# State sums moved from VectorE to ScalarE and an accumulating DMA, with the decays in SBUF

## The edit

Of the four token tiles of each state, one stays with VectorE. The other three are scaled by ScalarE into `weighed` in SBUF, and one DMA for each state, issued by GpSimd, adds them to `xs`. GpSimd waits for the DMA of the state before ahead of each. The decays go to four tiles in SBUF, `h_tok` gets four PSUM banks, `h` three buffers; `dbx` keeps two. The value product V runs as one float32 product instead of three products of float32r parts, so the rounding on ScalarE and the subtraction on GpSimd go. Softplus is one activation over a whole chunk instead of Abs, Relu, Exp, Ln and an addition on GpSimd. The rows of B are loaded one state at a time instead of two, and the offsets of the timetable change.

```diff
-BG = 2
+BG = 1
+H_DEEP = 3
+DBX_DEEP = 2
+DEC_DEEP = 4
+TOK_DEEP = 4
+W_DEEP = 2
...
-AHEAD = 1
-SUM_LATER = 4
+AHEAD = 3
+TURN_LATER = 6
+SUM_LATER = 7
+WEIGH_LATER = 7
+BEGUN_LATER = 3
...
+ON_VECTOR = 1
+WEIGHED = TT - ON_VECTOR
...
+        dec = sb("dec", [P, DEC_DEEP, T])
+        weighed = sb("weighed", [P, W_DEEP, WEIGHED, D])
...
-        dec = ps("dec", [P, 2, 512])
-        h_tok = ps("h_tok", [P, 2, 512])
+        h_tok = ps("h_tok", [P, TOK_DEEP, 512])
...
+            def accumulate(j, m):
+
+                k = N * j + m
+                pool.wait_ge(weighed_done, WEIGHED * (k + 1))
+                if k > 0:
+                    pool.wait_ge(landed, 16 * k)
+                pool.dma_start(xs[:, j % RING, ON_VECTOR:TT], weighed[:, k % W_DEEP], accum_op=ALU.add).then_inc(landed, 16)
...
-                act.activation(dec[:, unit % 2], dt[:, j % 2, g], ACT.Exp,
+                act.activation(dec[:, unit % DEC_DEEP], dt[:, j % 2, g], ACT.Exp,
                                scale=neg_a[:, g, n:n + 1]).then_inc(dec_ready, 1)
...
+            def weigh(it, j, unit):
+
+                m, t = divmod(unit, TT)
+                k = N * j + m
...
+                act.wait_ge(h_turned, N * TT * j + unit + 1)
+                if k >= W_DEEP:
+                    act.wait_ge(landed, 16 * (k - W_DEEP + 1))
+                act.activation(weighed[:, k % W_DEEP, t - ON_VECTOR], h_tok[:, unit % TOK_DEEP], ACT.Copy,
+                               scale=bc_tok[:, j % 2, t, N + m:N + m + 1]).then_inc(weighed_done, 1)
+
+            def step_sizes(it, j):
+
+                for g in range(DG):
+                    act.wait_ge(*read_through(it, j, "D", g))
+                act.activation(dt[:, j % 2], dt[:, j % 2], ACT.Softplus).then_inc(dt_ready, 1)
...
-                dve.tensor_tensor_scan(h[:, n % 2, g], dec[:, unit % 2], dbx[:, n % 2, g],
+                dve.tensor_tensor_scan(h[:, (N * j + n) % H_DEEP, g], dec[:, unit % DEC_DEEP],
+                                       dbx[:, (N * j + n) % DBX_DEEP, g],
                                        0.0 if j % PER_BATCH == 0 else state[:, n, g:g + 1],
                                        ALU.mult, ALU.add).then_inc(scanned, 1)
...
-                    if phase >= SUM_LATER and it.has(1):
-                        sum_column(it, it.i - 1, phase - SUM_LATER)
-                    if phase < SUM_LATER and it.has(2):
-                        sum_column(it, it.i - 2, phase - SUM_LATER + PHASES)
+                    if on_vector(phase - SUM_LATER):
+                        if phase >= SUM_LATER and it.has(1):
+                            sum_column(it, it.i - 1, phase - SUM_LATER)
+                        if phase < SUM_LATER and it.has(2):
+                            sum_column(it, it.i - 2, phase - SUM_LATER + PHASES)
...
-                    return ((key_low if part == 1 else key_high)[:, c, cols].bitcast(F32R),
-                            (w_v_low if part == 2 else w_v_high)[:, c].bitcast(F32R))
+                    return key[:, c, cols], w_v[:, c]
```

More of the change, by code:

```diff
@@ L6 @@
 F32 = mybir.dt.float32
-F32R = mybir.dt.float32r
 ALU = mybir.AluOpType
@@ L20 @@
 RING = 4
-BG = 2
+BG = 1
[4 more added lines that the diff above has]
+W_DEEP = 2
 PER_BATCH = 4
 WEIGHTS_LOADED = 16 * 11
-AHEAD = 1
-SUM_LATER = 4
+AHEAD = 3
[3 more added lines that the diff above has]
+BEGUN_LATER = 3
+STORE_AT = 5
+LOAD_AT = 6
+LN_LATER = 11
 PHASES = 4 * N
@@ L31, in some @@
     return [(piece, k, lag) for k in ks]
-ORDER = (some("K1", 0, 3) + some("R1", 0, 0, 1, 2, 3)
-         + some("T2", 2, 0) + some("V1", 0, 0) + some("T2", 2, 1) + some("V1", 0, 1) + some("T2", 2, 2)
-         + some("V1", 0, 2) + some("T2", 2, 3) + some("V1", 0, 3)
+ORDER = (some("K1", 0, 0, 1, 2, 3) + some("R1", 0, 0, 1, 2, 3)
+         + some("V1", 0, 0) + some("T2", 2, 0) + some("V1", 0, 1) + some("T2", 2, 1) + some("V1", 0, 2)
+         + some("T2", 2, 2, 3) + some("V1", 0, 3)
          + some("K2", 2, 0, 1, 2, 3)
@@ L44, with on_vector, read_of @@
          + some("T1", -1, 0) + some("V2", 2, 0) + some("T1", -1, 1) + some("V2", 2, 1)
[L45 to L55, removed]
+         + some("T1", -1, 2) + some("V2", 2, 2) + some("T1", -1, 3) + some("V2", 2, 3))
+PE_COST = {"T": 0.8, "Z": 0.5, "C": 0.3}
+PE_STEPS = {"T": 1, "Z": 1, "K": DG, "R": DG, "V": DG, "P": DG, "C": 1, "D": 1}
+ACT_STEPS = {"T": 2, "Z": 1, "K": 2, "R": 1, "V": 0, "P": 2, "C": 1, "D": 1}
+LATER = dict(T=0, Z=1, K=1, R=1, V=0, P=1, C=0, D=1, mix=1)
+SOFTPLUS_LATER = 2
+STATS_SLOT = 10
 KIND = {"1": 0, "2": 1, "Z": 2}
 LAGS = range(-1, 4)
+ON_VECTOR = 1
+WEIGHED = TT - ON_VECTOR
+def on_vector(unit):
+    return unit % TT < ON_VECTOR
+def read_of(unit):
+    m, t = divmod(unit, TT)
+    return ON_VECTOR * m + t + 1 if on_vector(unit) else WEIGHED * m + t - ON_VECTOR + 1
 def timetable():
@@ L68, in timetable @@
     pool = [[] for _ in range(N)]
-    begun_at, filled_at, read_at, split_at, normed_at = {}, {}, {}, {}, {}
+    begun_at, filled_at, read_at, normed_at = {}, {}, {}, {}
     steps = [(lag, p, k, s) for p, k, lag in ORDER for s in range(PE_STEPS[p[0]])]
@@ L85, in give_pool @@
     def give_pool(at, what, k):
-        slot = at // 4 + 1
+        slot = at // 4 + DBX_DEEP - 1
         pool[slot % N].append((slot // N, what, k, 0))
-        return 4 * slot - 1
+        return 4 * (slot - DBX_DEEP + 2) - 1
     for p, k in in_turn:
@@ L94, in timetable @@
         read_at[p, k] = at
-        if p == "D":
-            at = place(act, at + 1, "E", k, 0)
         if (p, k) == ("D", DG - 1):
-            at += LOGARITHMS
+            at += SOFTPLUS_LATER
             act[at % PHASES].insert(0, (at // PHASES, "L", 0, 0))
-            give_pool(at, "dt", 0)
-        if p[0] == "K":
-            split_at[p, k] = give_pool(at, "K" + p[1], k)
     for p, k in in_turn:
@@ L109, in timetable @@
             read_at[p, k] = give_pool(at, "A" + p[1], k)
-    for kind, at in (("2", 2 * PHASES + SUM_LATER), ("Z", read_at["V1", TT - 1] + 1), ("1", -PHASES + 4 * STATS_SLOT)):
+    for kind, at in (("2", 2 * PHASES + LN_LATER), ("Z", read_at["V1", TT - 1] + 1), ("1", -PHASES + 4 * STATS_SLOT)):
         for s in range(TT + 1):
@@ L118, in timetable, with check_order @@
         normed_at[kind] = at
-    check_order(begun_at, filled_at, read_at, split_at, normed_at)
+    check_order(begun_at, filled_at, read_at, normed_at)
     return pe, act, dve, pool
-def check_order(begun_at, filled_at, read_at, split_at, normed_at):
+def check_order(begun_at, filled_at, read_at, normed_at):
     for piece in ("T1", "T2", "Z"):
@@ L132, in check_order @@
         assert begun_at["K" + which, 0] > max(read_at["T" + which, g] for g in range(DG)), ("K", which)
-        assert begun_at["V" + which, 0] > max(split_at["K" + which, g] for g in range(DG)), ("V", which)
+        assert begun_at["V" + which, 0] > max(read_at["K" + which, g] for g in range(DG)), ("V", which)
     assert begun_at["P", 0] > max(read_at["Z", g] for g in range(DG))
@@ L186, in macaron_kernel @@
         w_k = sb("w_k", [P, DG, D])
-        w_v_high = sb("w_v_high", [P, DG, D])
-        w_v_low = sb("w_v_low", [P, DG, D])
+        w_v = sb("w_v", [P, DG, D])
         w_x = sb("w_x", [P, DG, PROJ])
@@ L206, in macaron_kernel @@
         carry = sb("carry", [P, 2, 2, DG])
-        relu = sb("relu", [P, DG, T])
-        key_high = sb("key_high", [P, DG, T])
-        key_low = sb("key_low", [P, DG, T])
+        key = sb("key", [P, DG, T])
         gate = sb("gate", [P, TT, D])
@@ L218, in macaron_kernel @@
         b_all = sb("b_all", [P, 2, BG, T])
-        dbx = sb("dbx", [P, 2, DG, T])
-        h = sb("h", [P, 2, DG, T])
-        w_v_raw = h[:, 0]
+        dbx = sb("dbx", [P, DBX_DEEP, DG, T])
+        h = sb("h", [P, H_DEEP, DG, T])
+        dec = sb("dec", [P, DEC_DEEP, T])
+        weighed = sb("weighed", [P, W_DEEP, WEIGHED, D])
         state = sb("state", [P, N, DG])
@@ L229, in macaron_kernel @@
         ring = ps("ring", [P, RING, 512])
-        dec = ps("dec", [P, 2, 512])
-        h_tok = ps("h_tok", [P, 2, 512])
+        h_tok = ps("h_tok", [P, TOK_DEEP, 512])
         weights_in = sem("weights_in")
         consts = sem("consts")
-        v_scaled = sem("v_scaled")
-        v_high = sem("v_high")
         a_exp = sem("a_exp")
@@ L250, in macaron_kernel @@
         squared = sem("squared")
-        rounded = sem("rounded")
-        key_split = sem("key_split")
         x_added = sem("x_added")
-        exp_done = sem("exp_done")
-        log_done = sem("log_done")
         dt_ready = sem("dt_ready")
@@ L263, in macaron_kernel @@
         summed = sem("summed")
+        weighed_done = sem("weighed_done")
+        landed = sem("landed")
         def after(value):
@@ L307, in _ @@
             for dst, src in ((eye[:], ident), (mu[:, 0], mu_r), (mu[:, 1], mu_k), (b_x[:], xp_b),
-                             (neg_a[:], a_log), (w_k[:], wk_t), (w_r[:], wr_t), (w_v_raw, wv_t), (w_x[:], xp_t),
```

(130 more changed lines are left out.)

## What the kernel has to compute

```python
def ffn(x):                       # W_r, W_k, W_v: 512 x 512
    x_prev = shift_by_one_token(x)
    xr = mu_r * x + (1 - mu_r) * x_prev
    xk = mu_k * x + (1 - mu_k) * x_prev
    r = sigmoid(xr @ W_r.T)
    return r * (square(relu(xk @ W_k.T)) @ W_v.T)

def ssm(x):                       # rank 64, N = 16 states
    dt_r, B, C = split(x @ x_proj_w.T + x_proj_b, [64, 80])
    dt = softplus(dt_r @ dt_proj_w.T + dt_proj_b)
    dA = exp(dt[..., None] * -exp(A_log))
    dBX = (dt * x)[..., None] * B[:, :, None, :]
    h = scan over tokens: h[t] = dA[t] * h[t-1] + dBX[t]
    return sum over n of h[..., n] * C[..., n]

x = x + 0.5 * ffn(layernorm(x))
x = x + ssm(layernorm(x))
x = x + 0.5 * ffn(layernorm(x))
```

## The kernel as it stood

| quantity | value |
|---|---|
| time, median of 3 | 4,675.17 us |
| the profiled execution: its time / its span | 4,672.72 us / 4,670.9 us |
| granted TensorE clock, mean | 0.965 |
| ScalarE waiting before the decays | 1,394.8 us, nearly all for a scan |
| VectorE busy between 2,000 and 2,584 us | 582.57 of 584 us |
| DMA, share of 16 engines' span (main queue) | 12.7% |

### Its profile

One profiled execution on the slowest core, in us unless ns is written; L12 is line 12 of the kernel. 1 busy time (PEld: TensorE's weight loads), 2 busy tenths in 40 slices (PEclk: granted clock), 3 DMA queues, 4 the chain that ended last, 5 costly groups with the idle time before them and its releaser, 6 DMA issues. The chain is left out here.

```text
span 4670.9 us, 53883 instructions
## 1 busy us (share of the span) xinstructions
PE 4037.4 (86%) x17664; PEld 2493.5 (53%) x17664; DVE 4481.1 (96%) x5729; ACT 2974.2 (64%) x4899; POOL 3508.6 (75%) x2188
## 2 busy tenths in 40 slices
PE   5788988988998888988988988988988988988866
PEld 3455555555555555555555555555555555555544
DVE  1899999999999999999999999999999999999995
ACT  3566766666766666766666766666766666766653
POOL 2777777787887777887787877777877777877773
PEclk8799999999999999999999999999999999999978
DMA  1011110111110111110111110111110111110110
GB/s 67 28 41 46 50 48 30 50 49 47 51 51 28 50 46 50 50 50 29 50 46 50 50 46 33 50 46 50 51 46 32 50 46 51 50 46 33 41 41 23
DMA packets 73304, 209.42 MB, mean 45 GB/s; under 512 B 6273, under 2 KB 6529, under 8 KB 72642
## 3 DMA queue, kind: packets, MB, share of 16 engines
q1 hardware_dynamic: 73026, 205.98, 12.7%
HBM read 171.35 MB, written 34.60 MB: 44 GB/s over the span
## 5 line engine op out<-in xcount | busy, mean ns | idle before, releaser
L434 POOL TENSOR_TENSOR dbx<-u,b_all 128x2048 f32<-128x2048 f32 x512 | 2332.8, 4556 | 0.1
L471 ACT ACTIVATE dec<-dt,neg_a 128x512 f32<-128x512 f32 x2048 | 1416.8, 692 | 1394.8 <-DVE h L602 1373.3
L602 DVE TENSOR_TENSOR_SCAN h<-dec,state,dbx 128x512 f32<-128x512 f32 x1536 | 1957.4, 1274 | 5.8 <-POOL dbx L434 5.0
L703 PEld LDWEIGHTS h_tok<-eye,h 128*128 128x128 f32 x8192 | 1013.0, 144 | 1415.4 <-DVE h L602 644.7
L703 PE MATMUL h_tok<-eye,h 128*128 128x128 f32 x8192 | 1293.7, 282 | 472.6 <-DVE h L602 401.1
L618 DVE SCALAR_TENSOR_TENSOR xs<-h_tok,bc_tok,xs 128x512 f32<-128x512 f32 x2048 | 1493.0, 729 | 10.7 <-PE h_tok L703 10.0
L753 PE MATMUL ring<-mixed,w_k 128*128 128x512 f32 x2048 | 1007.1, 606 | 39.2 <-DVE mixed L652 39.2
L753 PE MATMUL ring<-w_r,mixed 128*128 128x512 f32 x2048 | 993.6, 594 | 0.0
L602 DVE TENSOR_TENSOR_SCAN h<-dec,dbx 128x512 f32<-128x512 f32 x512 | 621.7, 1215 | 14.3 <-ACT dec L471 12.6
L392 POOL TENSOR_TENSOR xs<-xs,gated 128x512 f32<-128x512 f32 x256 | 326.9, 1283 | 333.6 <-DVE gated L666 330.4
L753 PEld LDWEIGHTS ring<-mixed,w_k 128*128 128x128 f32 x2048 | 351.7, 195 | 261.8 <-issue 259.1
(11 more groups left out here) (54 smaller groups left out, 3017.3 us busy)
## 6 DMA issues: line engine op xcount, KB each, us to landing
b_all<-scratch_b SPq DMA_DIRECT2D x256, 512.0 KB, 3.7
xs<-in_x SPq DMA_DIRECT2D x32, 1024.0 KB, 5.3
out_y<-xs SPq DMA_DIRECT2D x32, 1024.0 KB, 5.4
w_k<-in_wk_t SPq DMA_DIRECT2D x1, 1024.0 KB
w_r<-in_wr_t SPq DMA_DIRECT2D x1, 1024.0 KB
h<-in_wv_t SPq DMA_DIRECT2D x1, 1024.0 KB
scratch_b<-bc_t SPq DMA_DIRECT2D x64, 16.0 KB
w_x<-in_xp_t SPq DMA_DIRECT2D x1, 192.0 KB
```

The lines of the kernel that those rows point to most:

```text
L434: pool.tensor_tensor(dbx[:, n % 2], u[:], b_n, ALU.mult).then_inc(dbx_ready, 1)
L471: act.activation(dec[:, unit % 2], dt[:, j % 2, g], ACT.Exp, scale=neg_a[:, g, n:n + 1]).then_inc(dec_ready, 1)
L602: dve.tensor_tensor_scan(h[:, n % 2, g], dec[:, unit % 2], dbx[:, n % 2, g], 0.0 if j % PER_BATCH == 0 else state[:, n, g:g + 1], ALU.mult ...
L703: ins = pe.transpose(h_tok[:, unit % 2, g * P:(g + 1) * P], h[:, m % 2, g, t * P:(t + 1) * P], eye[:])
```

## A guess before measuring

It took VectorE to bound the kernel (4,481 of 4,671 us busy); afterwards scans (1,957 + 622), products (2,333), additions (327) and driving terms (164) take turns, 5,403 us, with filling and draining about 5,450, range 3,980 to 5,750.

## On the chip

New time over old: 1.2905, so slower.

The changed kernel takes 6,033.3 us (median of four runs, 6,031.86 to 6,035.63) against 4,675.4 us: ratio 1.2905, 95% interval 1.2882 to 1.2927. The prediction of 5,450 us had the direction and missed the size; 6,033 lies above its range.

What follows compares the result with a forecast made beforehand.

Steps and rivals of the forecast that it cites:

- scans and GpSimd's reads take turns: VectorE scans with both operands in SBUF and GpSimd's SBUF-reading work exclude each other: 5,403 us, held the likelier case.
- free overlap: VectorE scans and GpSimd products run side by side despite SBUF operands, ending near 4,050 us; chance of faster 0.36.
- The prediction's four groups: Scans (1,957 + 622), products (2,333), additions (327) and driving terms (164) on VectorE and GpSimd, taking turns: 5,403 us.
- with filling and draining about 5,450: Last step, whole kernel: filling and draining bring the 5,403 us of turns to about 5,450 us.
- Sums off VectorE: Three of four sums into the residual leave VectorE: 0.75 × 1,493 = 1,120 us less busy time.
- Scalings on ScalarE: ScalarE receives 1,536 scalings at 692 ns each, 1,063 us on top of 2,974.
- near 3,700: ScalarE's busy time in us after adding the scalings and taking off the rounding passes.
- The accumulating DMA of 768 KB: One DMA per state should fit between two states; nearest row a 1,024 KB load, 5.3 us to landing.
- Its issue, which had no price: GpSimd gains 512 DMA issues, for which no row of the old profile gave a time.
- the rival's 4,050 us: Scans and products overlap freely and, with 1,120 us off VectorE, the kernel ends near 4,050 us; chance of faster 0.36.

Runs made afterwards that it cites:

- a fill: Changed kernel with GpSimd's product dbx = u x B replaced by a memset of a constant into the same tile, decays still in SBUF: 4,650.8 us.

## Review

### Why the prediction had the direction and missed the size

**The main cause.** Moving the decays from PSUM to SBUF made both operands of every scan come from SBUF, and such a scan does not run beside a GpSimd instruction that reads SBUF; one of the two waits inside its instruction. A scan that begins under a `dbx` product lasted 5.05 us instead of 1.26 us, and the scans' busy time rose from 2,579 to 4,660 us while the sums' fell from 1,493 to 369. The old kernel with its decays in SBUF, and nothing else changed but the size of the B loads, took 6,751 us; the change with its decays in PSUM took 4,552 us, against 6,060 us with the same tile sizes in SBUF. The accumulating DMA and the small B loads are not the cause: both are in the 4,552 us kernel. The rest of the change is a gain in either memory: 6,751 to 6,060 us with two decay tiles in SBUF, 4,676 to 4,552 us with two in PSUM.

The Trainium skill, SBUF — State Buffer, section Who interferes with whom, says that a VectorE instruction with two SBUF inputs contends with a GpSimd instruction that reads SBUF, not with one that only writes it. The traces agree: 5.05 us under a product, 1.26 us under a fill.

**Right: scans and GpSimd's reads take turns.** The prediction held this likelier than free overlap, though no row of the old trace had such a scan beside such a product. The traces can be counted by own time alone: the last 1.26 us of each scan, and of each GpSimd computation as much as it takes unheld (4.50 us of a product, 1.28 us of an addition). By this count products and scans overlap by 111 us of the products' 2,304; in the old kernel by 1,300. The prediction's four groups (scans, products, additions, driving terms) cover about 5,075 us of the changed kernel's span where it had 5,403. The difference is mainly the 111 us, another 101 us in which additions and driving terms overlap scans, and the ends of scans that follow one another directly. With GpSimd's small computations it is about 5,180 us.

**Wrong: "with filling and draining about 5,450".** This step let the two sides follow each other without a gap and gave 47 us to all else, with no row for it. By the count above, the changed kernel has about 850 us in which neither a scan nor a GpSimd computation does its own work. About 180 us of it lie in the first 130 and last 90 us of the execution, the fill and the drain. For about 510 us of the rest VectorE does its other work (sums, mixing, statistics, gates). Most of what is left, 142 us, is one wait of VectorE per chunk, some 4.9 us each, for a tile that ScalarE prepares for mixing. The view of waits gives these with the ones in the fill:

```profile
DVE mixed L656 <- ACT mixed L511: 197.9, 34, 25.3
```

VectorE's other work is 1,159 us in all, and the prediction, which has no term for it, put all of it beside the turns. In fact about half of it (542 us) ran beside GpSimd's own work, and 254 us of that beside products. The likely reason is the order of VectorE's list: a scan that waits for a product stands at its head and lets nothing behind it pass. The old kernel with its decays in SBUF, which keeps all sums on VectorE, has about 1,100 us in which neither runs and 969 us of VectorE's other work in them: the term grows with that work. The trace before the change has such stretches too, 603 us by the same count, so a first size for the term could have been read there. So the size is about 5,180 + 850 = 6,030 us, with 850 where 47 was put; the turns themselves were taken too high, which hid part of the error.

**Right in size: the smaller terms.** Sums off VectorE: 1,120 us predicted, 1,124 measured. Scalings on ScalarE: 1,063 us predicted, 1,038 measured, ScalarE 3,575 busy against "near 3,700". (The prediction takes off only the rounding passes, 155 us in the old trace, which leaves 3,882; the shorter softplus, 178 us, is needed to come near 3,700.) The accumulating DMA of 768 KB landed in 5.8 us and fitted between two states, and GpSimd waited 19 us for landings in all. Its issue, which had no price, takes 0.89 us of GpSimd for each state, 454 us together. The 836 us that GpSimd waits for scaled tiles look large, but in one stretch that was read, the 4.40 us of such a wait (2,622.27 to 2,626.67 us) lie beside scans (2,617.81 to 2,626.89 us), where a product could not have run.

**Wrong: the rival's 4,050 us.** With free overlap the kernel was said to end near 4,050 us, a figure without a sum. With the decays in PSUM, where products and scans do overlap freely, it took 4,552 us, a gain of 2.6%. The prediction looked at VectorE, ScalarE and GpSimd and left out TensorE, which was already busy 4,037 us of the old kernel's 4,671, so that 4,050 us would have left it almost no idle time. The one float32 product V takes 998 us in the kernel with the decays in PSUM; the three float32r products took 336.7 + 336.4 + 320.6 = 994 us in the old one, so nothing came off:

```profile
L753 PE MATMUL ring<-w_v_high,key_high 128*128 128x512 f32 x1024 | 336.7, 431 | 22.6 <-DVE gated L666 22.6
L753 PE MATMUL ring<-w_v_low,key_high 128*128 128x512 f32 x1024 | 336.4, 433 | 0.0
L753 PE MATMUL ring<-w_v_high,key_low 128*128 128x512 f32 x1024 | 320.6, 422 | 0.0
```

That TensorE alone set the 4,552 us is not shown. It was idle for about 405 us there, and 299 us of that (204.6 + 94.4) went to waits for ScalarE and VectorE to have read a bank of `h_tok`, which had two banks in that kernel. How far four banks would have helped with decays in PSUM was not tried.

### What to carry to other kernels

Before moving an operand of a VectorE instruction from PSUM to SBUF, count its SBUF inputs and look at what GpSimd reads meanwhile: here the second input cost 1,508 us. When two engines take turns, add to the sum of both sides the time in which neither does its part; the trace of the kernel before gives a first size for it (603 us here, about 850 afterwards). When an engine is relieved, look at the busy time of every other engine for the next limit.

### What the runs showed of the hardware

- A held instruction looks busy: scans of 5 us with no idle time before them. Minimum, median and maximum (1,245, 1,270 and 10,429 ns) tell waiting from slowness where the mean of 2,320 ns does not.
- The exclusion goes both ways: in the changed kernel additions on GpSimd that begin under a scan take 2.15 us and the others 1.27, and 121 products that begin within 0.05 us after a scan take 5.5 to 5.7 us instead of 4.5. (Their means are no measure of it: with the decays in PSUM the additions' 1.41 us against 1.28 before comes from records that start before the instruction ahead has ended; without that overlap it is 1.24 us.)
- The order of the recorded starts does not always tell who waits: 76 scans recorded as begun up to 0.48 us before a product, half of them within 0.06 us, were held through it.
- The mean granted TensorE clock was 0.891 in the changed kernel, 0.965 before and 0.977 with the decays in PSUM: 1,315, 330 and 209 us of their spans at the lower level (1.2 GHz), the rest at 2.4 GHz. TensorE was busy 76%, 86% and 91% of the span, and the mean matmul of the key product took 670, 606 and 597 ns. What lowered the clock was not tested, and no part of the loss is put down to it.
